# A VectorE block transpose and a round trip through HBM in place of four TensorE transposes

### Which function is being tuned?

```python
def softpos_axis1(x, spos):
    n_subpos = spos.shape[0]
    m = x[:, :n_subpos, :]
    sel = jax.nn.softmax(m, axis=1)
    ext = jnp.einsum('bjt,jk->bkt', sel, spos)
    return jnp.concatenate([x, ext], axis=1)
...
xc = jax.lax.conv_general_dilated(x_pad, conv_w, window_strides=(1,), padding='VALID', rhs_dilation=(dilation,), dimension_numbers=('NCH', 'OIH', 'NCH'))
xc = xc + conv_b[None, :, None]
y0 = softpos_axis1(x, spos0)
y1 = softpos_axis1(xc, spos1)
return jnp.concatenate([y0, y1], axis=1)
...
h = _L0_tok_ref(x, ...)
h = h + _L0_attn_ref(_layernorm(h, axis=-1), ...)
h = h + _L0_ffn_ref(_layernorm(h, axis=-1), ...)
```

### What was edited?

From item 1 on, conv's block is no longer turned by TensorE. VectorE transposes it within 32 x 32 blocks (`turn_conv`, at the head of its step), SyncE writes the result to a scratch tensor in HBM (`spill_conv`, between the third and fourth turn of n2) and reads it back in four pieces (`move_conv`, ahead of the turns of p). Maximum and difference of the channel softmax then read an SBUF tile in four-dimensional views. Item 0 keeps TensorE's transposes. The channel softmax of x now comes before that of conv on VectorE, ScalarE and GpSimd, and SyncE's turn of conv's selection before the write of x to its scratch tensor.

```diff
--- before.py
+++ after.py
@@ -10,6 +10,7 @@
 I32 = mybir.dt.int32
 U32 = mybir.dt.uint32
 AX_X = mybir.AxisListType.X
+AX_XY = mybir.AxisListType.XY
 
 P = 128
 T = 512
@@ -93,6 +94,8 @@
         xe = sb("xe", [P, NT, P])
         x_blk = sb("x_blk", [P, NT, P])
         x_t = sb("x_t", [P, NT, P])
+        conv_blk = sb("conv_blk", [P, NT, P])
+        conv_t = sb("conv_t", [P, NT, P])
         ch_max = sb("ch_max", [P, 2, NT])
         ch_sum = sb("ch_sum", [P, 2, NT])
         ch_rcp = sb("ch_rcp", [P, 2, NT])
@@ -147,6 +150,7 @@
         fr = [ctx.enter_context(nc.psum_tensor(f"fr{k}", [P, T], F32)) for k in range(3)]
 
         x_dram = nc.dram_tensor("x_turn", [P, NT, P], F32, kind="Internal").ap()
+        conv_dram = nc.dram_tensor("conv_turn", [P, NT, P], F32, kind="Internal").ap()
 
         ids_loaded = sem("ids_loaded")
         pos_loaded = sem("pos_loaded")
@@ -188,6 +192,9 @@
         conv_ready = sem("conv_ready")
         h_conv_ready = sem("h_conv_ready")
         conv_t_ready = sem("conv_t_ready")
+        conv_turned = sem("conv_turned")
+        conv_spilled = sem("conv_spilled")
+        conv_moved = sem("conv_moved")
         ext_ready = sem("ext_ready")
         h_ext_ready = sem("h_ext_ready")
         ln1_step = sem("ln1_step")
@@ -265,6 +272,21 @@
                 for m in range(NT):
                     sp.dma_start(x_t[m * BLK:(m + 1) * BLK, :, :],
                                  x_dram[:, m, :].rearrange("(i p) t -> p i t", i=NT)).then_inc(x_moved, 16)
+
+            def spill_conv(g):
+                sp.wait_ge(conv_turned, g)
+                settle()
+                sp.dma_start(conv_dram[:, :, :], conv_blk[:, :, :]).then_inc(conv_spilled, 16)
+
+            def move_conv(g):
+                sp.wait_ge(conv_spilled, 16 * g)
+                settle()
+
+                sp.wait_ge(softpos_step[1], SOFTPOS_STEPS * g - 3)
+                settle()
+                for m in range(NT):
+                    sp.dma_start(conv_t[m * BLK:(m + 1) * BLK, :, :],
+                                 conv_dram[:, m, :].rearrange("(i p) t -> p i t", i=NT)).then_inc(conv_moved, 16)
 
             def turn_sel(i, w):
                 sp.wait_ge(sel_high[w], i + 1)
@@ -342,13 +364,15 @@
 
             def step(b, p, S=True, G=True, TW=True, FR=True):
                 g, e = b + 2, b + 3
+                if TW:
+                    move_conv(g)
                 if S:
                     for j in range(NT):
                         turn_p(b, j)
+                if TW:
+                    turn_sel(g, 1)
                 if FR:
                     spill_x(e)
-                if TW:
-                    turn_sel(g, 1)
                 if G:
                     store(b - 1, 1 - p, 0)
                     store(b - 1, 1 - p, 1)
@@ -370,8 +394,12 @@
                 if S:
                     turn_n2(b, 1)
                     turn_n2(b, 2)
+                if FR:
+                    spill_conv(e)
+                if S:
                     turn_n2(b, 3)
 
+            spill_conv(1)
             step(-1, 1, S=False, G=False)
             step(0, 0, G=False)
             with sp.Fori(0, (LAST - FIRST + 1) // 2) as k:
@@ -498,12 +526,12 @@
                     p_rest(b, 0)
                     p_rest(b, 1)
                     p_rest(b, 2)
-                if TW:
-                    sel_rest(g, 1)
-                if S:
-                    p_rest(b, 3)
                 if FR:
                     sel_rest(e, 0)
+                if S:
+                    p_rest(b, 3)
+                if TW:
+                    sel_rest(g, 1)
                 if more:
                     gather(e + 1)
                 if QV:
@@ -682,7 +710,6 @@
                     scores(b, p, 1)
                 if TW:
                     extension(g, 0)
-                    conv_transpose(g, p)
                 if S:
                     scores(b, p, 2)
                     scores(b, p, 3)
@@ -918,17 +945,18 @@
                     prob_half(b, 1)
                 if TW:
                     store_ext(g, p, 0)
-                    channel_exp(g, 1)
                 if S:
                     score_exp(b, 2)
                     prob_half(b, 2)
-                if TW:
-                    sel_half(g, 1)
+                if FR:
+                    sel_half(e, 0)
+                if TW:
+                    channel_exp(g, 1)
                 if S:
                     score_exp(b, 3)
                     prob_half(b, 3)
-                if FR:
-                    sel_half(e, 0)
+                if TW:
+                    sel_half(g, 1)
                 if QV:
                     query_half(f, 0)
                     query_half(f, 1)
@@ -1003,22 +1031,40 @@
                                     xe[:, :, :].rearrange("p j (m a) -> p j m a", m=NT).bitcast(U32)
                                     ).then_inc(x_turned, 1)
 
+            def turn_conv(g, p):
+                if not early(g, 2):
+                    dve.wait_ge(conv_spilled, 16 * g - 16)
+                nc.vector.transpose(conv_blk[:, :, :].rearrange("p m (c b) -> p c m b", c=NT).bitcast(U32),
+                                    h[p][:, CONV_BLK, :].rearrange("p (c m a) -> p c m a", c=NT, m=NT).bitcast(U32)
+                                    ).then_inc(conv_turned, 1)
+
             def channel_shift(i, w):
                 at = SOFTPOS_STEPS * i
                 if w == 0:
                     dve.wait_ge(xe_ready, i + 1)
                     src = xe[:, :, :]
-                else:
+                elif early(i, 1):
                     dve.wait_ge(conv_t_ready, i + 1)
                     src = fr[1][:, :].rearrange("p (c k) -> p c k", c=NT)
-                nc.vector.reduce_max(ch_max[:, w, :], src, AX_X).then_inc(softpos_step[w], 1)
+                else:
+                    dve.wait_ge(conv_moved, 64 * i)
+
+                    src = conv_t[:, :, :].rearrange("p i (c b) -> p c i b", c=NT)
+                nc.vector.tensor_reduce(ch_max[:, w, :], src, AX_XY if len(src.shape) == 4 else AX_X, ALU.max
+                                        ).then_inc(softpos_step[w], 1)
                 dve.wait_ge(softpos_step[w], at + 1)
                 if not early(i, 1):
 
                     dve.wait_ge(sel_split[w], i)
-                nc.vector.tensor_tensor(out=chan[w][:, :, :], in0=src,
-                                        in1=ch_max[:, w, :].unsqueeze(2).to_broadcast([P, NT, P]),
-                                        op=ALU.subtract).then_inc(softpos_step[w], 1)
+                if len(src.shape) == 4:
+                    nc.vector.tensor_tensor(out=chan[w][:, :, :].rearrange("p c (i b) -> p c i b", i=NT), in0=src,
+                                            in1=ch_max[:, w, :].unsqueeze(2).unsqueeze(3
+                                                                                       ).to_broadcast([P, NT, NT, BLK]),
+                                            op=ALU.subtract).then_inc(softpos_step[w], 1)
+                else:
+                    nc.vector.tensor_tensor(out=chan[w][:, :, :], in0=src,
+                                            in1=ch_max[:, w, :].unsqueeze(2).to_broadcast([P, NT, P]),
+                                            op=ALU.subtract).then_inc(softpos_step[w], 1)
 
             def channel_softmax(i, w):
                 at = SOFTPOS_STEPS * i
@@ -1213,12 +1259,11 @@
 
             def step(b, p, S=True, G=True, QV=True, TW=True, FR=True):
                 f, g, e, o = b + 1, b + 2, b + 3, 1 - p
+                if TW:
+                    dve.wait_ge(h_conv_ready, g + 1)
+                    turn_conv(g, p)
                 if FR:
                     embed(e)
-                if TW:
-                    dve.wait_ge(h_conv_ready, g + 1)
-                    ln1_stats(p, X_BLK)
-                    ln1_stats(p, CONV_BLK)
                 if S:
                     score_shift(b, 0)
                 if FR:
@@ -1227,17 +1272,20 @@
                 if S:
                     score_shift(b, 1)
                 if TW:
+                    ln1_stats(p, X_BLK)
+                    ln1_stats(p, CONV_BLK)
+                if FR:
+                    channel_softmax(e, 0)
+                if S:
+                    score_shift(b, 2)
+                if TW:
                     channel_shift(g, 1)
+                if S:
+                    score_shift(b, 3)
+                if TW:
+                    channel_softmax(g, 1)
                     dve.wait_ge(h_ext_ready, 2 * g + 1)
                     ln1_stats(p, XEXT_BLK)
-                if S:
-                    score_shift(b, 2)
-                if TW:
-                    channel_softmax(g, 1)
-                if S:
-                    score_shift(b, 3)
-                if FR:
-                    channel_softmax(e, 0)
                 if G:
                     for j in range(NT):
                         add_ffn(b - 1, o, j)
```

(23 more changed lines are left out.)

### What does the profiler show before the change?

One profiled execution on the slowest core, in us unless ns is written; L12 is line 12 of the kernel. 1 busy time (PEld: TensorE's weight loads), 2 busy tenths in 40 slices (PEclk: granted clock), 3 DMA queues, 4 the chain that ended last, 5 costly groups with the idle time before them and its releaser, 6 DMA issues.

```text
span 1756.0 us, 28684 instructions
## 1 busy us (share of the span) xinstructions
PE 1722.2 (98%) x7898; PEld 787.4 (45%) x7898; DVE 1233.6 (70%) x2940; ACT 912.7 (52%) x1771; POOL 981.7 (56%) x874
## 2 busy tenths in 40 slices
PE   7889999999999999999999999999999999999998
PEld 3334444444444444444444444444444444444443
DVE  4767667777677777666777766777767777766654
ACT  2346555455555545645454555545555554565533
POOL 3345656556565655555656565655656565554434
PEclk8889999999999999999999999999999999999999
DMA  6234444444444453444445344444444445444334
GB/s 195 66 67 81 113 105 111 108 107 100 100 115 105 108 119 82 108 109 111 104 114 118 73 116 105 110 105 117 91 100 114 106 110 116 87 106 103 93 76 102
DMA packets 537061, 183.17 MB, mean 104 GB/s; under 512 B 494656, under 2 KB 511552, under 8 KB 537024
## 3 DMA queue, kind: packets, MB, share of 16 engines
q1 hardware_dynamic: 532928, 174.34, 43.0%
q0 software_dynamic: 4096, 8.40, 2.1%
HBM read 23.21 MB, written 41.94 MB: 37 GB/s over the span
## 4 chain that ended last, share of the span: by engine, by line
PE 88%; DVE 4%; ACT 2%; issue 2%; DMA 2%; SPq 1%; POOL 0%; POOLq 0%; DVEq 0%; ACTq 0%
PE mm L550 23%; PE mm L551 23%; PE mm L552 23%; PE mm L618 6%; PE mm L619 6%; PE fr L560 1%; PE fr L561 1%; PE fr L562 1%; PE mm L634 1%; PE fr L574 1%; PE fr L576 1%; PE fr L575 1%; PE fr L583 1%; ACT w_sb L842 0%; DMA sel_t_lo<-sel_n_lo 0%
## 5 line engine op out<-in xcount | busy, mean ns | idle before, releaser
L463 POOL TENSOR_TENSOR n_lo<-w_sb,n_hi 128x512 f16<-128x512 f32 x128 | 148.2, 1158 | 232.5 <-ACT n_hi L849 232.3
L456 POOL TENSOR_TENSOR w_sb<-w_sb 128x512 f16<-128x512 f32 x128 | 151.7, 1185 | 197.2 <-ACT w_sb L871 197.1
L853 ACT ACTIVATE q_hi<-mm,q_bias 128x512 f16<-128x512 f32 x128 | 88.0, 687 | 251.8 <-PE mm L552 251.8
L550 PE MATMUL mm<-nt_hi,m_hi 128*128 128x512 f16 x512 | 195.9, 383 | 6.5 <-DMA nt_lo<-n_lo 3.8
L550 PE MATMUL mm<-vo_hi,nt_hi 128*128 128x512 f16 x512 | 195.3, 381 | 6.5 <-DVE q_lo L1076 6.5
L551 PE MATMUL mm<-nt_lo,m_hi 128*128 128x512 f16 x512 | 195.9, 383 | 0.0
L552 PE MATMUL mm<-nt_hi,m_lo 128*128 128x512 f16 x512 | 195.8, 382 | 0.0
L551 PE MATMUL mm<-vo_lo,nt_hi 128*128 128x512 f16 x512 | 195.2, 381 | 0.0
L552 PE MATMUL mm<-vo_hi,nt_lo 128*128 128x512 f16 x512 | 195.1, 381 | 0.0
L550 PE MATMUL mm<-v_hi,pt_hi 128*128 128x512 f16 x512 | 194.1, 379 | 0.8 <-DMA pt_lo<-w_sb 0.8
L550 PE MATMUL mm<-nt_hi,q_hi 128*128 128x512 f16 x512 | 194.0, 379 | 0.0
(11 more groups left out here) (133 smaller groups left out, 3390.8 us busy)
## 6 DMA issues: line engine op xcount, KB each, us to landing
out_h<-res SPq DMA_DIRECT2D x64, 256.0 KB, 2.7
out_h<-w_sb SPq DMA_DIRECT2D x64, 256.0 KB, 2.6
x_turn<-x_blk SPq DMA_DIRECT2D x32, 256.0 KB, 2.2
x_t<-x_turn SPq DMA_DIRECT2D x128, 64.0 KB, 2.7
w_sb<-in_w_qkv SPq DMA_DIRECT2D x8, 256.0 KB, 4.6
gathered_sb<-in_emb,idx POOLq DMA_INDIRECT x128
nt_hi<-n_hi SPq DMA_TRANSPOSE x128, 2.3
nt_lo<-n_lo SPq DMA_TRANSPOSE x128, 2.3
```

Source lines behind the costliest of these rows:

```text
L456: nc.gpsimd.tensor_tensor(out=p_lo[:, j, :], in0=prob[:, j, :], in1=p_hi[:, j, :], op=ALU.subtract).then_inc(p_split, 1)
L463: nc.gpsimd.tensor_tensor(out=n2_lo[:, j, :], in0=n2[:, j, :], in1=n2_hi[:, j, :], op=ALU.subtract).then_inc(n2_split, 1)
L550: nc.tensor.matmul(dst[:, :], a_hi(c), b_hi(c), start=(c == 0), stop=False)
L853: nc.scalar.activation(q_hi[:, j, :], mm[QUERY_BANK[j]][:, :], ACT.Identity, bias=q_bias[:, j:j + 1]).then_inc(q_high, 1)
```

### What were the times without the change?

| what | value |
|---|---|
| median of 3 runs | 1753.49 us (1752.01 to 1757.22) |
| profiled execution: own time, span | 1757.81 us, 1756.0 us |
| TensorE (PE) busy | 1722.2 us, 98% |
| VectorE (DVE) busy | 1233.6 us, 70% |
| ScalarE (ACT) busy | 912.7 us, 52% |
| GpSimd (POOL) busy | 981.7 us, 56% |
| mean granted TensorE clock | 0.991 |
| hardware DMA queue: packets' share of 16 engines | 43.0% |
| chain that ended last | PE 88%, DVE 4%, ACT 2%, issue 2%, DMA 2% |

### What happened to the run time?

Change in run time: -0.65%.

The changed kernel took 1743.28 us in the median of 5 runs (1742.01 to 1744.23) against 1753.49 us (1752.01 to 1757.51, 5 runs) for the kernel before: ratio 0.9935, 95% interval 0.9919 to 0.995. Run once more on another occasion it took 1743.73 us against 1757.62 us (17 runs), ratio 0.9924 (0.9908 to 0.9939). The changed kernel repeats well; the kernel before scatters more, between 1752 and 1763 us.

A forecast was written before the change was run, and what follows sets the result against it. The prediction took TensorE to bound the kernel where the change acts: 1753.5 us, minus 13.3 for transposes removed in 31 steps, plus 4 lost once in the first step, gives 1744 us, between 1738 and 1752.

The forecast's parts named there:

- three terms: Whole kernel: 1753.5 us for the kernel before, minus 13.3 us of transposes, plus 4 us lost in the first step.
- four f32 transposes of 0.43 us together: TensorE, each of 31 steps: the removed transposes held it 0.43 us per step, so 13.3 us go, all on the path.
- VectorE's block transpose (0.71 us), the write and the reads would hide: Steady step: one VectorE transpose, a 256 KB write (2.2 us) and four 64 KB reads (2.7 us each) cost nothing.
- the prediction had them land just in time: Steady step: the four reads land just about when VectorE reaches conv's maximum, each about 2.7 us in landing.
- The way to a slower kernel that it named: Steady steps: late reads delay VectorE and ScalarE; TensorE waits 0.7 us in 31 steps, 22 us, giving 1766; slower 0.07.
- the selection is still turned well before TensorE's second extension: Steady step, SyncE: turns of p start some 2 us later but partly waited for GpSimd; selection still in time, no cost.
- 4 us of loss: First step, once: write and reads add 2.2 + 2.7 us plus issue to a 15 us stretch with little other TensorE work.
- 3.8 us in all: TensorE between 120 and 1600 us: its total waiting for others, so steady-step time on TensorE is time of the kernel.

### Why was the prediction right, and what it did not see?

The forecast was 1744 us, between 1738 and 1752; 1743.28 was measured. Two of its three terms were right in cause and near in size; it also missed a gain of about 4 us, and came out at the mark because the kernel before was put too low by about as much.

**The main cause: TensorE time.** The prediction said that TensorE bounds the kernel and that four f32 transposes of 0.43 us together, in each of 31 steps, would come off the path, 13.3 us. This is what happened. The steady step fell from 52.02 to 51.59 us. With four transposes of a constant put back on TensorE and everything else left as changed, the kernel took 1755.53 us, 12.3 more than the changed kernel, at steps of 52.02 us. With the round trip taken away as well as the transposes (the softmax then reads the block unturned) it took 1740.06 us, 12.3 less than the same order of work with the transposes on TensorE, 1752.39.

**What hides in the steady steps.** The prediction said that VectorE's block transpose (0.71 us), the write and the reads would hide. In the regular steps they do: with and without them the step is 51.58 to 51.59 us. SyncE's turns of n2 cover the flight of the write, and in the middle of the kernel the reads have landed about 2.3 us before VectorE starts conv's maximum; the prediction had them land just in time. The way to a slower kernel that it named, a wait of 0.7 us in every step because the reads come late, did not occur, except in one step: there VectorE waited 0.6 us for the reads, and TensorE then 1.5 us for the turned selection.

The prediction also said that the selection is still turned well before TensorE's second extension, as SyncE's turns of p were partly waiting for GpSimd's low halves. That is the step which holds least well. Between 150 and 1600 us SyncE waited for the halves of p 63.9 us in the kernel before, all of it for ScalarE's, and 5.2 us in the changed one; with the new order and no trip it was still 65.8, and 7.3 for GpSimd's. So the trip's write and reads used up this room. In that kernel without the trip, TensorE doing the transposes, the low half of the selection was issued less than 4 us ahead of its extension in one of 29 steps; in the changed kernel it was in 7 and, in another execution, in 3. The first of these two had three longer steps, 1.9 us together, and the second none.

**The first step.** The prediction put 4 us of loss there. TensorE waited 4.0 us for the turned selection (4.2 in another execution), part of which a later wait gave back. By the medians the trip costs 3.2 us in all; with item 1 turned by TensorE again, and the trip starting with item 2, the kernel took 1740.93 us and the first step 40.27 us instead of 43.09. The first step is thus 2.8 us longer by the trip, and the 4 us were a little high.

**What was missed: the order.** The change also moves SyncE's turn of conv's selection ahead of the write of x, and the softmax of x ahead of that of conv. The prediction does not speak of it and so put it at nothing. With the new order alone and TensorE's transposes kept, the kernel took 1752.39 us against 1756.48 for the kernel before, ratio 0.9973 (0.9964 to 0.9982); with the SyncE swap alone, 1754.47 us against 1757.62, ratio 0.9978 (0.9965 to 0.999). The prediction had read the waits of TensorE in the steady stretch as 3.8 us in all and called the stretch full. But 1.1 us of them were waits of the second extension for that very selection, in two steps of one execution. Six steps of that execution took 52.2 to 52.8 us instead of 52.02, and in all six the second extension's first matmul started late, 0.39 to 0.98 us after the matmul ahead of it instead of 0.22; in four of them by too little to be listed as a wait. In the profiled executions of the order alone and of the swap alone all six are gone, which accounts for 2.3 to 2.5 us between the third convolution and the last. The swap issues the selection's low half 0.66 us sooner after p's last turn. That this explains the whole gain is not shown: the rest of the 3 to 4 us, and why the transfer takes 3.4 to 4.6 us in some steps (median 2.5), stay open.

**Why the total still fitted.** The prediction forecast a gain of 9.3 us net. The comparison with the result gave 10.2 us, the later one with more runs 13.9. The sum began at 1753.5, the median of three runs. In 21 and in 17 later runs the kernel before had medians of 1756.48 and 1757.62 us: 12 of these 38, at a mean granted clock of 0.994, took 1752.0 to 1756.3 us, the other 26, at 0.988 to 0.993, 1755.7 to 1762.7. From a middle of 1757, 1757 - 12.3 (transposes) - 4 (order) + 3 (trip) gives 1744. The missed gain and the low starting point cancelled, which is luck.

The Trainium skill, "VectorE: DVE Perf Modes", section "The three transpose paths", states for a 128 x 128 bf16 transpose 390 ns on TensorE, 311 ns on VectorE in 32 x 32 blocks only, and 1309 ns by DMA. An estimate of the gain from its TensorE figure would be 31 x 4 x 0.39 = 48 us; the runs gave 12.3, because f32 transposes in a full queue follow each other at 0.43 / 4 = 0.11 us, while the trace shows 0.27 us for a single one. That VectorE turns within 32 x 32 blocks agrees with this kernel, which needs the trip through HBM to put the blocks in place.

### What carries over to other kernels?

When one engine is full in the steady part, work taken off it is worth its pace (the distance of two starts), not its shown duration, and a longer path elsewhere is free as long as its result lands before its reader gets there. Ask also what stands behind the new work in the same queue: the trip's own reads nearly always landed in time, but the selection issued after them was late in some steps. Look at the first pass of a software pipeline separately: the same round trip that was free in nearly all of 30 steps cost about 3 us in the one that had too little other work. And a wait that shows in only two steps of one trace still marks a transfer with too little room; compare the starts of the matmuls there, since shorter delays are not listed as waits. Issuing that transfer one place earlier, ahead of the write of x, was worth 0.2%.

### What did the runs show of the hardware that was not expected?

The granted clock of TensorE in the setup differs from execution to execution of one kernel and moves all that follows. Windows of 40 to 50 us (length; busy time of PE, PEld, DVE, ACT, POOL; PEclk; DMA share; GB/s), first of the changed kernel, then of the same kernel in another execution:

```profile
40.00:50.00 10.00, 10.00 (x26) 4.64 (x26) 2.38 (x6) 2.36 (x5) 0.53 (x1) 0.83 0.24 66
```

```profile
40.00:50.00 10.00, 10.00 (x29) 5.87 (x30) 1.25 (x5) 1.12 (x2) 0.00 (x0) 0.66 0.38 74
```

TensorE was busy all through both, and the granted clock, which changes between 1.2 and 2.4 GHz, was in the mean 0.83 of the upper level in one and 0.66 in the other. The second convolution began at 61.11 us in the first and at 63.83 in the second, of the same kernel (63.98 in the kernel before). The step that starts with the third convolution differed too, 49.62 us at a granted clock of 0.97 against 51.10 us at 0.93. So of the 15.9 us between the spans of the two kernels, 1756.0 and 1740.1, the 2.9 us up to the second convolution need not come from the change; the gain is therefore taken from medians and from steps and not from the two spans.
